# A mixer's loop unrolled over two groups, with first weights split one pass ahead and sums and growth reordered

**Profile.** How to read it: one execution, slowest core, us unless ns; L and a number is a source line. 1 busy time by engine, 2 the same in 40 slices (tenths; PEclk the granted TensorE clock), 3 DMA queues, 4 the chain that set the end, 5 groups by cost and what they waited for, 6 DMA issues and landing times. The chain is left out here.

```text
span 3451.4 us, 51967 instructions
## 1 busy us (share of the span) xinstructions
PE 3061.3 (89%) x16052; PEld 2448.5 (71%) x16052; DVE 1910.7 (55%) x3124; ACT 1614.1 (47%) x3108; POOL 1247.4 (36%) x972
## 2 busy tenths in 40 slices
PE   6999999999797789889889889889889889889798
PEld 5888888888675567767767667767667667667586
DVE  5666666566433365465565565565565565565551
ACT  3566555555221545545445445445445445445220
POOL 3243433332122344344343344343343344343221
PEclk9999999999898899989989999999999999999899
DMA  1000000000110211111111111111111111111011
GB/s 61 31 30 30 30 18 23 20 31 1 49 47 10 63 43 38 57 41 41 54 41 43 47 46 45 51 43 44 46 43 50 42 47 50 44 44 44 31 47 45
DMA packets 72708, 139.14 MB, mean 40 GB/s; under 512 B 13280, under 2 KB 14560, under 8 KB 71456
## 3 DMA queue, kind: packets, MB, share of 16 engines
q1 hardware_dynamic: 72480, 136.30, 13.0%
HBM read 133.37 MB, written 2.10 MB: 39 GB/s over the span
## 5 line engine op out<-in xcount | busy, mean ns | idle before, releaser
L1022 POOL TENSOR_TENSOR mx_w_lo<-mx_raw,mx_w_hi 128x512 fp32r<-128x512 f32 x288 | 369.6, 1286 | 669.9 <-ACT mx_w_hi L1098 669.7
L1010 POOL TENSOR_TENSOR mx_u_lo<-mx_u,mx_u_hi 128x512 fp32r<-128x512 f32 x130 | 166.1, 1278 | 267.7 <-ACT mx_u_hi L1083 266.4
L1513 DVE TENSOR_TENSOR mx_pairs<-mx_A,mx_cb 128x512 f32<-128x512 f32 x256 | 165.0, 686 | 148.8 <-ACT mx_A L1163 129.2
L1478 DVE SCALAR_TENSOR_TENSOR mx_acc<-mx_A,mx_conv_s,mx_acc 128x511 f32<-128x511 f32 (+2 forms) x192 | 143.6, 748 | 179.0 <-ACT mx_acc L1117 174.5
L1098 ACT ACTIVATE mx_w_hi<-mx_raw 128x512 fp32r<-128x512 f32 x288 | 178.2, 625 | 136.7 <-DMA mx_raw<-in_w_mix 136.2
L1163 ACT ACTIVATE mx_A<-mx_A 128x512 f32<-128x512 f32 x256 | 137.4, 581 | 224.0 <-PE mx_A L1350 224.0
L366 POOL TENSOR_TENSOR at_by_cos<-at_by_cos,at_by_sin 128x512 f32<-128x512 f32 x80 | 103.4, 1293 | 353.0 <-DVE at_by_sin L509 353.0
L91 PE MATMUL mx_O<-mx_o_hi,mx_u_lo 128*128 128x512 f32 x520 | 224.7, 432 | 0.0
L1478 DVE SCALAR_TENSOR_TENSOR mx_acc<-mx_Y,mx_conv_s,mx_acc 128x511 f32<-128x511 f32 (+2 forms) x192 | 143.5, 747 | 128.4 <-ACT mx_acc L1117 123.9
L91 PE MATMUL mx_A<-keep_xT_hi,mx_w_lo 128*128 128x512 f32 x384 | 176.8, 460 | 38.0 <-POOL mx_w_lo L1022 32.1
L92 PE MATMUL mx_O<-mx_o_lo,mx_u_hi 128*128 128x512 f32 x520 | 207.1, 398 | 0.0
(11 more groups left out here) (234 smaller groups left out, 8876.1 us busy)
## 6 DMA issues: line engine op xcount, KB each, us to landing
mx_raw<-in_w_mix SPq DMA_DIRECT2D x352, 256.0 KB, 2.6
rope_stage<-in_w_qkv SPq DMA_DIRECT2D x8, 1536.0 KB, 6.4
f_raw<-in_L_gu SPq DMA_DIRECT2D x20, 512.0 KB, 3.3
rope_stage<-in_w_o SPq DMA_DIRECT2D x8, 1024.0 KB, 5.3
f_d_raw<-in_L_d SPq DMA_DIRECT2D x20, 256.0 KB, 2.9
tables_signs<-mx_parts SPq DMA_DIRECT2D x192, 4.0 KB, 1.7
keep_resid<-in_x SPq DMA_DIRECT2D x1, 2048.0 KB, 8.5
out<-keep_resid SPq DMA_DIRECT2D x1, 2048.0 KB, 7.3
```

Source lines behind the costliest of these rows:

```text
L1010: pool.tensor_tensor(u_lo[:, m], u[:, m], u_hi[:, m].bitcast(F32), ALU.subtract)\
L1022: pool.tensor_tensor(w_lo[:, n % WS], raw[:, load_no(w.b, "w", n) % 2], w_hi[:, n % WS].bitcast(F32), ALU.subtract).then_inc(q["w_lo"], 1)
L1478: dve.scalar_tensor_tensor(acc[:, ci % 2, t:], bank_of(n)[:, 0:SEQ - t], conv_s[:, ci, 3 - t:4 - t], acc[:, ci % 2, t:], ALU.mult, ALU.add)\
L1513: dve.tensor_tensor(pairs[:, n % PS], A[n % 2][:].rearrange("p (h t) -> p h t", h=4), cb[:, (n // QUADS) % 2].unsqueeze(1).to_broadcast([P ...
```

**Old kernel.**

- median of 3 runs: 3447.38 us (3441.25 to 3466.14)
- the profiled execution, its own time: 3453.13 us
- its span: 3451.4 us
- TensorE (PE), busy: 3061.3 us, 89% of the span
- VectorE (DVE), busy: 1910.7 us, 55%
- ScalarE (ACT), busy: 1614.1 us, 47%
- GpSimd (POOL), busy: 1247.4 us, 36%
- mean granted TensorE clock: 0.936
- DMA: 139.14 MB, mean 40 GB/s
- first and last product with mixer weights: at 1138 us and 3174 us

**Computes.**

```python
proj = input_states @ in_proj_w.T              # gate 8192, x 8192, B 1024, C 1024, dt 128
xBC = silu(conv(xBC) + conv_b)                 # causal, 4 taps per channel
dt = softplus(dt + dt_bias); dA = dt * A       # 128 heads of 64, 8 groups, state 128
cum = cumsum(dA) within a chunk
scores = einsum(Cc, Bc) * exp(cum_i - cum_j) (i >= j) * dt_j
y_intra = scores @ x
states = einsum(dt * exp(cum_last - cum), B, x)      # carried from chunk to chunk by exp(cum_last)
y_inter = einsum(C * exp(cum), state in front of the chunk)
y = y_intra + y_inter + D * x
g = y * silu(gate)
g = g * rsqrt(mean over a group of g*g + eps) * norm_w
out = g @ out_w.T
```

**Modification.** An iteration of the loop holds two groups (four passes) instead of one. The weights of a pass's first three tiles are loaded and split by ScalarE and GpSimd at the end of the pass in front (`next_weights`, `first_stage` ahead of the first pass). There are three raw buffers instead of two, and six output tiles instead of four are split during the projections, from the fifth tile on instead of the ninth. The sums of squares of a chunk are separated from the high halves (`squared`), and the first ones of a pass are taken by TensorE behind the fourth product instead of the second. The growth of a chunk is made between its first two and its last two decays instead of at the end of the chunk in front. The output product of a chunk is cut into pieces of 4, 2 and 2 tiles. VectorE scales x ahead of the taps of the same step and adds out at the end of a chunk. Three blocks of zeros are added to the weights in memory, for the loads ahead of a pass that does not exist.

```diff
     PS = 3
+    RAWS = 3
...
     with Scope(nc, "mx") as s:
-        raw = s.sb("raw", [P, 2, KT, P])
+        raw = s.sb("raw", [P, RAWS, KT, P])
...
-        EARLY_OUT = 4
+        EARLY_OUT = 6
...
+        def splits_out(n):
+
+            return (n - 5) // 2 if n >= 5 and n % 2 and (n - 5) // 2 < EARLY_OUT else None
...
+            order += [(b, "o", m) for m in range(EARLY_OUT, MT)] * (b == 0)
+            return order + [(b, "next", n) for n in range(WS)]
...
-            with eng.Fori(0, GROUPS) as g:
-                for b in range(BATCH):
-                    body(Step(eng, g, b))
+            if first_stage:
+                first_stage()
+            with eng.Fori(0, GROUPS // 2) as i:
+                for g in (2 * i, 2 * i + 1):
+                    for b in range(BATCH):
+                        body(Step(eng, g, b))
             if last_stage:
                 last_stage(Step(eng, GROUPS, 0))
 
...
+                def next_weights(n):
+                    w.need("w_hi", NPROJ + n + 1)
+                    low_weights(n, raw_of(w.b, "next", n))
 
...
-                for n in range(NPROJ):
+                low(w, 0, 0)
+                low(w, 0, 1)
+                for n in range(WS, NPROJ):
                     weights(n)
-                    if n in (1, 2):
-                        low(w, 0, n - 1)
-                    if n == 4:
+                    if n == 6:
                         root(w, 0)
                 late_x(0)
                 for c in range(NC):
...
                         low(w, c, 1)
-                        with_skip(c, 0)
-                        with_skip(c, 1)
                     if 0 < c < NC - 1:
                         w.need("s_done", 2 * c)
                         w.need("silu", CONVS)
                         w.need("exps", 2)
...
+                    if c:
+                        with_skip(c, 0)
+                        with_skip(c, 1)
                     if c < NC - 2:
                         late_x(c + 1)
+                    if c == NC - 1:
+                        next_weights(0)
                     if c:
                         root(w, c)
+                next_weights(1)
+                next_weights(2)
 
...
+            def first_stage():
+                for n in range(WS):
+                    pool.wait_ge(q["w_hi"], NPROJ + n + 1)
+                    low_weights(n, raw_of(1, "next", n))
+
...
+            def squared(w, j, h):
+
                 w.after("sq_sum", 2 * j + h)
-                act.activation(square[:], u[:, m], ACT.Square).then_inc(q["sq"], 1)
+                act.activation(square[:], u[:, tiles_of(h)], ACT.Square).then_inc(q["sq"], 1)
...
+                def next_weights(n):
+                    w.loaded("next", n)
+                    w.need("tile", NPROJ - WS + n + 1)
+                    high_weights(n, raw_of(w.b, "next", n))
...
-                for n in range(WS):
-                    weights(n)
-                for n in range(NPROJ - 2):
...
+                high(w, 0, 0)
+                squared(w, 0, 0)
+                high(w, 0, 1)
+                weights(3)
+                tap0(0, 0)
+                squared(w, 0, 1)
+                tap0(1, 1)
+                first_part()
+                silu(0)
+                weights(4)
+                more_part(1, 32)
+                more_part(1, 64)
+                tap0(2, 2)
+                weights(5)
+                silu(1)
+                more_part(2, 64)
+                tap0(3, 3)
+                weights(6)
+                silu(2)
+                skip(0)
+                gate(4)
+                weights(7)
+                silu(3)
+                skip(1)
+                keep_b()
+                for n in range(5, NPROJ - 2):
                     if n in GATE_AT:
                         gate(n)
                     else:
                         tap0(conv_no(n), n)
-                    if n < 2:
-                        high(w, 0, n)
-                    if n == 3:
-
-                        w.need("cumT", 1)
-                        w.gone("d_full")
...
-                    if n == 4:
-
-                        w.need("turned", 1)
-                        w.gone("new_full")
...
                     weights(n + WS)
-                    if n in (1, 2, 3):
-                        silu(n - 1)
-                        if n == 3:
-                            skip(0)
-                    elif n > 3 and n - 1 in X_AT:
+                    if n > 5 and n - 1 in X_AT:
                         silu(conv_no(n - 1))
                         skip(conv_no(n - 1) - 2)
-                    if n == 3:
-                        w.need("remain", 1)
-                        act.activation(parts[32:64], remains[32:64], ACT.Copy).then_inc(q["part"], 1)
-                        act.activation(parts[64:96], remains[64:96], ACT.Copy).then_inc(q["part"], 1)
-                    if n == 4:
-                        w.need("remain", 2)
-                        act.activation(parts[64:96], remains[64:96], ACT.Copy).then_inc(q["part"], 1)
                     if w.b == 0 and splits_out(n) is not None:
                         out_weights(splits_out(n))
...
                 for c in range(NC):
                     if c:
-                        high(w, c, 1)
                         exponential(QUADS * c)
                         exponential(QUADS * c + 1)
+                        high(w, c, 1)
+                        squared(w, c, 1)
+                        growth(c, 0)
+                        growth(c, 1)
                     exponential(QUADS * c + 2)
                     exponential(QUADS * c + 3)
                     if c == 0 and w.b == 0:
                             out_weights(m)
                     if c < NC - 1:
                         high(w, c + 1, 0)
-                        growth(c + 1, 0)
-                        growth(c + 1, 1)
+                        squared(w, c + 1, 0)
                         keep_cb(c + 1)
+                for n in range(WS):
+                    next_weights(n)
...
-                    w.gone("cb_done")
+
+                    w.need("part", 1)
+                    w.need("remain", 1)
                 w.need("sq_sum", 2 * j + 2)
...
-            def out(w, j, h):
-
...
+            def out(w, j, first, last):
+
+                w.need("u_lo", 2 * j + -(-last // (MT // 2)))
...
                         w.need("late_gate", 2)
-                        if w.b == 0:
-                            w.need("o_lo", MT)
-                for m in range(h * MT // 2, (h + 1) * MT // 2):
+                if j == 1 and w.b == 0:
+                    w.need("o_lo", last)
+                for m in range(first, last):
                     mm = product(pe, O[:], u_hi[:, m], u_lo[:, m], o_hi[:, m], o_lo[:, m], m == 0, m == MT - 1)
-                if h == 1:
+                if last == MT:
                     mm.then_inc(q["out"], 1)
...
                     if k == 0:
-                        w.need("remain", 1)
+                        w.need("mean", 1)
...
-                    elif n % QUADS < 2:
+                    elif c and n % QUADS >= 2:
                         w.need("g_done", 2 * (c - 1) + n % 2 + 1)
                     else:
                         w.need("m_done", n - 1)
...
                 def growths(c, h):
 
-                    w.need("m_done", QUADS * (c - 1) + 3 + h)
+                    w.need("m_done", QUADS * c + 1 + h)
...
                 for n in range(NPROJ - 1):
                     project(n)
                     if n == 1:
-                        square_sums(w, 0)
-                    if n == 2:
                         w.need("tab", 2)
-                        w.need("mean", 1)
+                        w.gone("mean")
+                        w.gone("cb_done")
                         for c in range(NC):
                             mm = pe.transpose(T[0:96, toks(c)], cum_s[:, c].rearrange("p r h -> p (r h)"), ident[:])
                         mm.then_inc(q["cumT"], 1)
-                        out(w, 0, 0)
-                        out(w, 0, 1)
+                    if n == 2:
+                        out(w, 0, 0, MT // 2)
+                    if n == 3:
+                        square_sums(w, 0)
+                        out(w, 0, MT // 2, MT)
                     if n in TURN_AT:
                         turn(TURN_AT[n])
                 exponents(0)
                 exponents(1)
                 c_dot_b(0)
                 project(NPROJ - 1)
-                for c in range(NC):
+                exponents(2)
+                exponents(3)
+                within(0)
+                within(1)
+                new_state(0, 0)
+                new_state(0, 1)
+                within(2)
+                within(3)
+                c_dot_b(1)
+                for c in range(1, NC):
                     n = QUADS * c
-                    if c:
-                        from_state(c, 0)
-                        from_state(c, 1)
```

(158 more changed lines are left out.)

52 lines of the change are left out of this document (28 added, 24 removed).

**Outcome.** Run time went down by 9.9%.

The kernel after takes 3112.57 us (median of 4 runs, 3109.45 to 3115.4) against 3451.49 us for the kernel before in the same runs: 339 us less, a ratio of 0.9015 with a 95% interval of 0.8979 to 0.9051. The profiled execution spans 3107.7 us.

What follows compares the result with a forecast made beforehand. TensorE was taken to bound the kernel: 28.8 us idle and 13 us lowered clock in each of 8 groups gave 336 us. With 80 us left for new waits, about 255 us gained: 3190 us, range 3115 to 3305.

Steps and rivals of the forecast that it cites:

- the reserve: Growth between weighings in 48 chunks and VectorE's tighter chunk 0 order: a quarter of the gain, 80 us, left for that.
- a ceiling of 336 us: TensorE over 8 groups: if all idle time and lowered clock went, 28.8 + 13 = 42 us a group, 336 us.
- The idle term: TensorE's four waits in a group, 28.8 us: scaled x 12.0, exponents behind growth 7.6, sums of squares 6.6, first weights 2.6.
- The clock term: Batch 0 pass against batch 1 pass: 13 us extra busy time a group, same 630 matmuls at a lower clock.
- the 110 us that the prediction took as its floor: Each of 16 passes: about 110 us of TensorE work in full-speed terms, 1760 us in all.
- The stretch at 0.77: TensorE's granted clock after one of the four waits, against 1.00 for a stretch without one.
- 96 us of scaled x: Transposes waiting for scaled x, 12.0 us a group; VectorE scaling x ahead of the next three taps was to reach it.
- 60 us of growth: Exponents waiting behind growth, 7.6 us a group; growth behind the first weighing and six early output tiles were to reach it.

**Why the prediction was wrong in size and right in cause.**

- **The main cause.** TensorE bounded the mixer, and the change took away its waits; the clock that fell behind them came back with them. In the mixer its idle time went from 242.5 to 31.9 us (210.6 us less), and the same matmuls took 1735.1 instead of 1861.8 us of busy time (126.7 us less) as the granted clock rose from 0.92 to 0.99. Together that is 337 of the 344 us between the two profiled executions; the medians are 339 us apart, 3451.5 and 3112.6 us. With growth, VectorE's order, the first sums of squares and four early output tiles instead of six put back, idle and busy time both came back, 150.9 and 71.6 us.
- **The step that failed: the reserve.** The prediction added up a ceiling of 336 us (28.8 us of waits and 13 us of clock in each of 8 groups), and then kept a quarter of it, 80 us, for new waits that growth between two weighings and VectorE's tighter order in chunk 0 would make. No duration stood behind the quarter. It gave 3190 us with a lower bound of 3115 us, which left out even the 3111 us that the ceiling gives. The trace after has no wait of TensorE for growth at all, and 0.7 and 0.2 us in turn at chunk 1, for low halves of u. These add up to about 7 us over 16 passes, not 80 us, and the time came out 2.4 us under the range.
- **The ceiling itself** came out right in sum by luck, as two errors in its terms cancel. The idle term was 230 us against 210.6 us measured, because three branches back (9.8 us in sum) and the 7 us at chunk 1 stayed, and the idle time at the end of the mixer grew by 2 us. The clock term was 104 us against 126.7 us: it had been read from the difference between the two kinds of pass, and the faster kind was itself not at full speed (109.6 us busy at a granted clock of 0.99). After, the 216.0 us from one wait at chunk 1 to the one two passes later hold 215.0 us of busy time at a clock of 1.00, which is 107.5 us a pass, not the 110 us that the prediction took as its floor.
- **The clock.** The pass over batch 0 before ran at a granted clock of 0.89, that is, part of the time at 1.2 GHz and the rest at 2.4 GHz. Behind a wait of 7.0 us a matmul of 512 columns took 0.61 to 0.63 us instead of 0.39 us. The stretch at 0.77 that the prediction read takes in such a wait; the 5 us right behind it ran at 0.51. The Trainium skill, "TensorE: Matmul & The Clock Gate", section "Part 1: The HAM clock gate (the "warmup" mystery)", describes these two levels and says that activity releases the throttle; the trace agrees, as behind a wait of 4.1 us in the kernel after the matmuls took 0.63 us each at first and, 3 us of work later, 0.39 to 0.40 us.
- **Single waits were priced wrongly, though their sum was nearly right.** The prediction set one part of the change against each wait: VectorE's order against 96 us of scaled x, and growth's place with the two more early output tiles against 60 us of growth. With VectorE's old order put back alone, its wait came back as 33.5 us and the kernel took 3149.5 us, 37 us more. With growth alone put back on TensorE and ScalarE, its wait came back as 30.0 us and the kernel took 3138.0 us, 25 us more. Both at once, together with four early output tiles instead of six and the sums of squares in their old place, took 3333.2 us: 221 us more, or 213 us by the ratios to the kernel before on either chip, nearly two thirds of the gain. The short waits left the clock alone and the longer ones did not: behind each wait of 1.4 or 1.5 us in these three kernels the next 5 us ran at 1.00, and behind the waits of 5.5 us for growth and of 4.0 and 5.3 us for sums of squares at 0.50 to 0.55. The busy time shows it: 6.5 and 5 us more with growth or VectorE's order put back alone, 71.6 us more with all four.
- **Growth's place was not what made most of its long wait.** Before, ScalarE stood 5.2 us for raw output weights in chunk 0, and growth came behind them in its order. With six output tiles split early and nothing else changed, the wait fell from 7.1 to 2.7 us. That kernel gained only 20 us, since other waits grew as the early tiles crowded the two raw buffers: ScalarE's waits for raw projection weights went from 136 to 192 us.
- **Why scaled x waited so long.** TensorE's wait depended on ScalarE as well. `turn` is TensorE's transpose of x, and the taps are the steps of the convolution, the first made by ScalarE and the others by VectorE. Before, ScalarE came to the first tap of the tile behind the turned one 2.4 us after that turn had begun, and VectorE could scale x only behind the other taps:

```profile
2086.26 0.60 PE L1322 MATMUL mx_T<-keep_ident,mx_act_x 128*128 128x128 f32 x4
...
2088.70 0.78 ACT L1117 ACTIVATE mx_acc<-mx_S,mx_conv_s 128x512 f32<-128x512 f32 x1
...
2092.41 0.68 DVE L1490 TENSOR_TENSOR mx_x_dt<-mx_T,mx_dt_s 128x512 f32<-128x512 f32 x1
...
2093.23 0.63 PE L1322 MATMUL mx_T<-keep_ident,mx_act_x 128*128 128x128 f32 x4 [3.63 <-DVE mx_x_dt L1490]
```

  With growth, VectorE's order, the sums of squares and the number of early output tiles put back, but ScalarE's order of the first projections, the third raw buffer and the weights ahead left as after, VectorE works in its old order too, and the first tap comes 0.2 us behind the start of the turn:

```profile
1654.62 0.60 PE L1390 MATMUL mx_T<-keep_ident,mx_act_x 128*128 128x128 f32 x4
1654.82 0.78 ACT L1160 ACTIVATE mx_acc<-mx_S,mx_conv_s 128x512 f32<-128x512 f32 x1 [0.31 <-PE mx_S L93]
...
1658.53 0.68 DVE L1571 TENSOR_TENSOR mx_x_dt<-mx_T,mx_dt_s 128x512 f32<-128x512 f32 x1
...
1659.35 0.63 PE L1390 MATMUL mx_T<-keep_ident,mx_act_x 128*128 128x128 f32 x4 [1.39 <-DVE mx_x_dt L1571]
```

  The lines of each trace read in order of time: the turn, the first tap, scaled x, the next turn with its wait, which is 3.63 us in the first and 1.39 us in the second. The 2.2 us by which the tap came sooner are the 2.2 us by which the wait is shorter. In the passes over batch 0 of the kernel before there was a second such wait, of 4.0 to 4.8 us; there ScalarE stood 1.8 us for a raw output tile and split it ahead of the tap, and the wait is 0.6 us in the kernel with the four parts put back, where that tile comes earlier in the pass. The Trainium skill, "PSUM — Partial Sum Buffer", section "Engine vs sequencer instructions", states that the queues of ScalarE and VectorE are strictly first in, first out; the trace of before agrees, as the turned x was there at 2086.9 us, and VectorE scaled it only at 2092.4 us, behind the taps and the addition of the output in its order.
- **The branch back** was a small part. With one group per iteration the kernel took 3129.2 us, 17 us more for four more branches back, about 4 us each.
- **What stays open.** Of the 339 us, 213 to 221 us hang on four parts together: growth's place, VectorE's order, the place of the sums of squares, and two of the six early output tiles. How these share it is not known, as the sums of squares and the tiles were not put back alone. With the four put back TensorE waited as long as before for growth (62.6 against 60.4 us) and for sums of squares (59.9 against 57.2 us), but 32.3 instead of 96.4 us for scaled x, so most of what this kernel still gained lies in that one wait. It kept the weights split ahead, the third raw buffer, ScalarE's new order, the earlier start of the output tiles and the longer iteration. The longer iteration was run alone (17 us), the others were not, so their shares are not known; that ScalarE's waits for raw projection weights were 14 us in it and 136 us before speaks for the buffers and the weights ahead, but does not part them from ScalarE's order.

**What to carry to other kernels.**

When the engine that bounds a stage has several waits per pass, add up all of them, and add the busy time that runs at the lower clock. If the change reaches every one of them, take that sum as the forecast, keep it inside the range, and keep a reserve only for a new wait whose length is worked out from durations on the path. Do not divide the sum among the parts of the change: the same edit was worth 108 us while other waits stood, and 37 us once they were gone. Where a late transfer sits in the order of an engine ahead of work that has nothing to do with it, moving that transfer pays only if its buffers do not hold up the work that it now stands among.

**What the runs showed of the hardware.**

Whether a wait of TensorE cost clock went in the main with its length. In the mixer, the 5 us behind every wait of 0.3 to 1.5 us ran at a granted clock of 1.00, in the kernel before, in the kernel after and in those with something put back. Behind the waits of 3.6 to 7.2 us in the kernel before they ran at 0.50 to 0.73. In between, length alone does not tell: of 16 waits of 3.3 us for sums of squares, 14 were followed by 5 us at 0.50 or 0.51 and two (at 2068 and 2850 us) by 5 us at 1.00. What made the difference is not shown. A branch back after about 430 us of work cost TensorE 2.8 to 4.1 us of standing still, and the 5 us in which it took up work again behind the longest one ran at 0.66 of full speed.
